# Delta-rule layers: the output projection spread over the stage, rows cleared first, the second stage's inversion in one piece

**Trace summary.** One profiled execution on the slowest core, in us unless ns is written; L12 is line 12 of the kernel. 1 busy time (PEld: TensorE's weight loads), 2 busy tenths in 40 slices (PEclk: granted clock), 3 DMA queues, 4 the chain that ended last, 5 costly groups with the idle time before them and its releaser, 6 DMA issues. The chain is left out here.

```text
span 2837.3 us, 42760 instructions
## 1 busy us (share of the span) xinstructions
PE 2342.2 (83%) x15946; PEld 1380.7 (49%) x15946; DVE 1906.5 (67%) x4350; ACT 1232.0 (43%) x2009; POOL 648.4 (23%) x612
## 2 busy tenths in 40 slices
PE   5756888887767999995999999879599999986698
PEld 2232333333233444433777777644377777764443
DVE  2345777778845777766888888722688888871332
ACT  4555666566633222243444444335244444432332
POOL 0003777777720000002122121100222111200000
PEclk9877899899888999997998889889698899987699
DMA  1000000000010000000222222210122222221000
GB/s 36 0 10 1 0 0 1 0 1 0 1 45 0 0 1 0 0 28 23 51 52 46 46 46 46 46 27 1 28 52 46 46 46 46 49 43 29 0 0 30
DMA packets 280815, 65.81 MB, mean 23 GB/s; under 512 B 272970, under 2 KB 274467, under 8 KB 280227
## 3 DMA queue, kind: packets, MB, share of 16 engines
q1 hardware_dynamic: 280610, 63.09, 11.1%
HBM read 44.20 MB, written 18.86 MB: 22 GB/s over the span
## 5 line engine op out<-in xcount | busy, mean ns | idle before, releaser
L1002 POOL TENSOR_TENSOR ma_hc<-ma_state,ma_c 128x508 f32<-128x508 f32 x256 | 297.6, 1188 | 220.0 <-DVE ma_state L1102 139.6
L2185 DVE TENSOR_TENSOR fw_lane_x<-fw_lane_x,fw_lane_p 128x126 f32<-128x126 f32 (+22 forms) x992 | 298.8, 301 | 25.7
L2192 DVE TENSOR_TENSOR fw_lane_p<-fw_lane_a,fw_lane_x 128x126 f32<-128x126 f32 (+22 forms) x992 | 272.0, 274 | 33.2 <-DMA fw_lane_a<-fw_a_dram 7.7
L847 PE MATMUL ma_ps_y<-ma_hc,const 128*128 128x508 f32 x480 | 227.5, 605 | 0.1
L1207 ACT ACTIVATE ex_sig<-ex_gate,ex_gate_scaled 128x508 f32<-128x508 f32 x128 | 87.6, 684 | 275.2 <-PE ex_gate L1177 275.2
L1102 DVE TENSOR_TENSOR_SCAN ma_state<-ma_da,ma_ps_dbx 128x510 f32<-128x510 f32 x176 | 203.6, 1197 | 0.4
L2036 ACT ACTIVATE fw_u_new<-fw_p 64x512 f32<-64x512 f32 x128 | 75.7, 591 | 215.1 <-PE fw_p L1891 176.4
L1767 PE MATMUL fw_p<-fw_w,xn 128*127 128x512 f32 (+1 forms) x384 | 142.4, 516 | 30.6 <-POOL fw_x_t L1714 21.0
L1089 DVE TENSOR_TENSOR ma_ps_dbx<-ma_ps_b,ma_dtx 128x508 f32<-128x508 f32 x176 | 112.4, 684 | 71.9 <-PE ma_ps_b L821 71.4
L1710 POOL MEMSET fw_k_rows<- 128x512 f32 x4 | 2.1, 526 | 667.7 <-POOLq L81 667.7
L1726 POOL TENSOR_TENSOR fw_kb_first<-fw_k_rows,fw_kb_scale 127x512 f32<-127x512 f32 x32 | 33.4, 1043 | 500.2 <-DVE fw_kb_scale L2143 500.2
(11 more groups left out here) (319 smaller groups left out, 5146.8 us busy)
## 6 DMA issues: line engine op xcount, KB each, us to landing
fw_lane_a<-fw_a_dram SPq DMA_DIRECT2D x64, 256.0 KB, 3.7
fw_a_dram<-fw_a_t SPq DMA_DIRECT2D x128, 64.0 KB, 1.9
fw_x_dram<-fw_lane_x SPq DMA_DIRECT2D x64, 128.0 KB, 2.9
fw_x_rows<-fw_x_dram SPq DMA_DIRECT2D x128, 64.0 KB, 2.1
fw_x_t<-fw_x_dram SPq DMA_DIRECT2D x128, 64.0 KB, 2.1
x_in<-in_x SPq DMA_DIRECT2D x4, 512.0 KB
ex_gate_up<-in_gate_up SPq DMA_DIRECT2D x1, 2048.0 KB
out<-h SPq DMA_DIRECT2D x1, 2032.0 KB, 6.2
```

The source lines that it names most:

```text
L847: pe.matmul(y_sum[h][:, 0:W2], k.ident, hc[(2 * n + h) % 8][:, :], start=False, stop=n == DS - 1).then_inc(s["y_add"], 2 if n - 1 in PAIRE ...
L1002: pool.tensor_tensor(two(hc[m % 8][:, :]), state[m % 4][:, :, 1:L + 1], two(c_kept[n % 4][:, :]), ALU.mult).then_inc(s["hc"], 1)
L2185: dve.tensor_tensor(below, below, p, ALU.add).then_inc(inverted[j], 1)
L2192: dve.tensor_tensor(p, lane_a[1 - par][:, j:j + 1, j + 1:BLOCK].to_broadcast(shape), lane_x[1 - par][:, 0:shape[1], j:j + 1].to_broadcast( ...
```

**Old kernel.**

- median of three runs: 2841.8 us
- profiled execution: 2839.13 us, its span 2837.3 us
- TensorE (PE) busy: 2342.2 us, 83% of the span
- VectorE (DVE) busy: 1906.5 us, 67%
- ScalarE (ACT) busy: 1232.0 us, 43%
- GpSimd (POOL) busy: 648.4 us, 23%
- granted TensorE clock, mean: 0.887
- first delta-rule layer: its clearing begins at 1287.10 us

**Computes.**

```python
def delta_rule(q, k, v, beta):
    def step(W, inp):
        qt, kt, vt, bt = inp
        wk = jnp.einsum('bhde,bhe->bhd', W, kt)
        v_new = bt * (vt - wk)
        W = W + jnp.einsum('bhd,bhe->bhde', v_new, kt)
        out = jnp.einsum('bhde,bhe->bhd', W, qt)
        return (W, out)
    W0 = jnp.zeros((bsz, H, D, D), dtype=q.dtype)      # H = 8 heads, D = 64
    _, outs = jax.lax.scan(step, W0, (q, k, v, beta))
    return outs

def fast_ff(x, ln_g, ln_b, slow_w, out_w):
    h = layer_norm(x, ln_g, ln_b)
    qkvb = jnp.einsum('sbi,oi->sbo', h, slow_w).reshape(slen, bsz, H, 3 * D + 1)
    q, k, v, beta = jnp.split(qkvb, [D, 2 * D, 3 * D], axis=-1)
    q, k, beta = softmax(q), softmax(k), sigmoid(beta)
    attn = delta_rule(q, k, v, beta)
    return x + jnp.einsum('sbd,od->sbo', attn.reshape(slen, bsz, H * D), out_w)

out = fast_ff(out, ..., fw_slow_w[0], fw_out_w[0])
out = ffn(out, ...)
out = fast_ff(out, ..., fw_slow_w[1], fw_out_w[1])
```

**Patch.** GpSimd clears the key and query rows first and signals; the rest is cleared behind them, with a second signal. TensorE no longer waits for the clearing at its start, but before its first transposition of scaled rows, for both signals; VectorE still waits for one. In the second stage (b = 1) VectorE does the whole preparation first and then all half-steps of the inversion in one piece. The output projection's four products are placed two before the first transposition, one behind it, and one behind the block products below the diagonal, with its signal behind the last. Two waits ahead of the block products change places.

```diff
         @block.gpsimd
         def _(pool):
-            for u in chunks:
-                for t in (k_rows[u], q_rows[u], rhs[u]):
-                    pool.memset(t[:, :, :], 0.0)
-            for t in (*kb_first, kb_last):
+            for t in (*k_rows, *q_rows):
+                ins = pool.memset(t[:, :, :], 0.0)
+            ins.then_inc(cleared, 1)
+            for t in (*kb_first, kb_last, *rhs):
                 pool.memset(t[:, :, :], 0.0)
             pool.memset(state[:, :, :, :], 0.0)
             pool.memset(x_t[:, :, :, :, :], 0.0).then_inc(cleared, 1)
-            pool.wait_ge(cleared, 1)
+            pool.wait_ge(cleared, 2)
...
         @block.tensor
         def _(pe):
             pe.wait_ge(loaded, n_loaded)
-            pe.wait_ge(cleared, 1)
...
                     pe.wait_ge(s[free], count)
+                    if name == "kb" and u == 0:
+                        pe.wait_ge(cleared, 2)
                     pe.wait_ge(s[ready], c + u + 1)
...
                     settle()
+                    pe.wait_ge(s["out_t"], outputs_before)
                     pe.wait_ge(s["x_turned"], batches)
-                    pe.wait_ge(s["out_t"], outputs_before)
...
-                def project_out():
+                def project_out(first, last):
 
                     if b < 3:
                         return
                     pe.wait_ge(s["out_t"], c - 4)
-                    for p in range(NP):
+                    for p in range(first, last):
                         mm = pe.matmul(bank[:, PROJECT, 0:L], w_out[:, p, :], out_t[:, p, :],
                                        start=p == 0, stop=p == NP - 1)
-                    mm.then_inc(s["projected"], 1)
+                    if last == NP:
+                        mm.then_inc(s["projected"], 1)
...
                 project_v(0)
-                project_out()
+                project_out(0, 2)
                 turn("kb", 0, kb_first[b % 3], TURN_KB[0], "kb", "beta_exp", b + 1)
+                project_out(2, 3)
                 below_blocks()
+                project_out(3, 4)
                 turn("k", 0, k_rows[0], TURN_K[0], "rows_k", "shift_k", c + 1)
                 corner_blocks()
...
+                if b == 1:
+                    for u in chunks:
+                        maximum("k", u)
+                        shift("k", u)
+                    dve.wait_ge(s["beta_exp"], b + 1)
+                    dve.tensor_scalar(beta[:, :, :, :], beta[:, :, :, :], 1.0, None, ALU.add)\
+                        .then_inc(s["beta_one"], 1)
+                    sums("k", 0)
+                    dve.wait_ge(s["beta_one"], b + 1)
+                    dve.reciprocal(beta[:, :, :, :], beta[:, :, :, :]).then_inc(s["beta"], 1)
+                    inverse_sums("k", 0)
+                    maximum("q", 0)
+                    scale_kb(0)
+                    shift("q", 0)
+                    sums("k", 1)
+                    inverse_sums("k", 1)
+                    maximum("q", 1)
+                    scale_kb(1)
+                    shift("q", 1)
+                    sums("q", 0)
+                    inverse_sums("q", 0)
+                    sums("q", 1)
+                    inverse_sums("q", 1)
+                    go_on(0, 2 * BLOCK - 2)
+                    for u in chunks:
+                        mask_qk(u, 0)
+                        mask_qk(u, 1)
+                    return
```

**Estimate beforehand.** Inside the two delta-rule layers TensorE and VectorE were taken to bound each other stage by stage, behind a short serial start-up. From 2841.8 us, 13 us of start-up gain and zero for the rest gave 2829 us, range 2820 to 2837.

**After the run.** Run time stayed within half a per cent, down by 0.26%.

The changed kernel took 2832.61 us (median of 12 runs, 2826.32 to 2836.45) against 2838.07 us before (12 runs, 2834.03 to 2845.19). The ratio is 0.9974 with a 95% interval of 0.9963 to 0.9985: 7 us faster, between 4 and 11 (ratio times 2838; the two medians by themselves differ by 5.5 us). The time lies inside the predicted range; the gain is about half of the 13 us that the prediction summed.

What follows compares the result with a forecast made beforehand.

Steps and rivals of the forecast that it cites:

- Start-up: Start of both delta-rule layers: projections run beside the clearing, first scaled rows 6 to 7 us earlier each, about 13 us.
- The second stage's inversion in one piece: Second stage of each layer: inversion starts behind the last query-row exponential, ends about when it did; plus or minus 1 us.
- VectorE's 3 us wait for the transferred blocks: Second stage: this 2.95 us wait was to go, since VectorE prepares rows meanwhile.
- The spread of the output products: Twelve-odd steady stages: TensorE arrives otherwise but finishes no earlier, since VectorE's order sets its waits; zero, a few microseconds of risk.
- the delayed addition: About 30 stages: VectorE's addition, or the late inversion, delayed some 0.6 us each, 18 us in all, ending at 2847 us.

**Why the prediction was right, and which term was mis-sized.**

The main cause of the gain is that TensorE no longer waits for GpSimd's clearing at the start of the two delta-rule layers. The clearing order alone made the kernel 11.6 us faster (ratio 0.9959, 0.9944 to 0.9974); the whole change made it 7 us faster (0.9974, 0.9963 to 0.9985), because its spread of the output products gave some 4 us back (without the spread the ratio was 0.9958).

*Start-up, forecast 13 us, right and a little high.* The forecast was that the 6.6 us chain from the first projection to the first scaled rows would run beside the clearing, 6 to 7 us earlier in each layer. The first scaled rows came 13.60 us behind the first clearing before and 7.76 after, 5.84 us earlier; in every kernel with the new clearing order and in both layers it was 7.75 to 7.77. Twice 5.84 is 11.7 us, which is what the clearing order alone gained. The missing 1 us a layer is VectorE's: the chain took 7.57 us instead of 6.56, since an operation of 127x16 elements took 1.65 us instead of 0.16, and a sum 1.57 instead of 0.68, while GpSimd cleared the last, largest tile. The Trainium skill, page "GPSIMD Engine Reference", section Specifications, has GpSimd's SBUF interfaces shared with VectorE, with contention for those VectorE instructions that run in a 2-port mode or have two inputs in SBUF. The first of the two durations agrees with such contention, while the sum may only have stood behind that operation; no run shows in which mode the two instructions ran.

*The second stage's inversion in one piece, forecast nothing within 1 us a layer, not contradicted.* By itself it measured 0.9998 (0.9985 to 1.001), an interval wider than the forecast. VectorE's 3 us wait for the transferred blocks became a 3.09 us wait for the last exponential of the query rows.

*The spread of the output products, forecast zero with a few microseconds of risk, right in the steady stages as far as can be seen and too low at the layers' ends.* In the steady stages the sizes fit: a stage at the full granted clock took 32.74 us before and 32.71 after. TensorE's short waits joined into one longer wait: in the twelve stages between 1400 and 1800 us its wait for GpSimd's rows grew from 7.9 to 18.3 us, while those ahead of the corner products and of the block products shrank from 8.2 and 7.1 to 2.4 and 2.8; together 23.2 us before and 23.5 after. But in the stages that no longer prepare a sequence TensorE's list is nearly empty ahead of the block products: it waits for the transposed blocks. Before, all four output products were made in that wait, at no cost. After, the fourth stood behind the block products, and VectorE's addition stood waiting for it 2.87 and 3.25 us in the first layer's two such stages. TensorE's corner products wait for that addition: in all three traces with the spread in these stages they started 4.53 us behind the transposition of the blocks (once 4.30), in all five without it 4.05 to 4.11.

From the last preparing stage's copy of the unit blocks to the layer's last addition the three traces with the spread in these stages took 83.5 to 86.2 us, mean 85.1; the five without it 82.4 to 84.8, mean 83.1: 2.0 us a layer, 4 us in all. Alone, the spread made the kernel 7 us slower (1.0025, 1.0013 to 1.0037).

Only about half of the 2.0 us is shown to be that delay. VectorE took most of its standing back, since its next wait, for TensorE's joined products, shrank from 5.51 to 3.02 us. The corner products' 0.48 and 0.47 us make the 0.95 us by which the last addition of the first layer came later. The rest of the mean comes with a lower clock: these stretches had a mean granted clock of 0.74 to 0.78 with the spread and 0.76 to 0.79 without. The last wait shows it: it took 6.09 us with TensorE at the full clock, and up to 8.72 with the clock at a mean of 0.67, in three of the six stretches with the spread and two of the ten without. The kernel before had one of each:

```profile
1892.56 0.42 DVE L2174 TENSOR_TENSOR r<-fw_p,r 128x254 f32<-128x254 f32 x1 [6.09 <-PE fw_p L1959]
...
2598.54 0.42 DVE L2174 TENSOR_TENSOR r<-fw_p,r 128x254 f32<-128x254 f32 x1 [8.72 <-PE fw_p L1959]
```

Whether the spread itself brings the lower clock there is not shown.

The prediction had named the delayed addition as its risk, and looked for it in about 30 stages at 0.6 us each; it came in two stages of each layer, at about 3 us of waiting, of which about 0.5 us a stage reached the end.

*Where the range was lucky.* The sum started from 2841.8 us, the median of three runs; over twelve the kernel before took 2838.07. The start 3.7 us too high hid half of what the gain fell short of, so that the time missed by 3.6 us, while the medians' gain of 5.5 us missed the 13 by 7.5.

*What fell.* The first explanation of the shortfall was the clock in the steady stages: with the spread, steady stages at a mean granted clock of 0.86 took 35.9 us beside others at 1.00 with 32.7, where before most had 0.90 and 34.1. The pattern is real: 35.6 us or more took 20 of the 78 steady stages with the spread, and 4 of the 130 without, though one of the six layers with it had only one. But the sum does not change. Over the thirteen steady stages of a layer the three kernels with the spread there averaged 440.4 us (six layers), the five without it 440.8 (ten layers).

*What stays open.* The split of the spread's cost rests on differences of 2 to 6 us between kernels whose own intervals are 3 to 4 us wide to each side; the average over four kernels and the traces of the last stages point to the last stages, and a cost or gain of some 3 us in the steady stages is not excluded.

**What to carry to other kernels.**

Look at the start and the end of a software pipeline by themselves: a piece of work that fills a wait in the steady stages may stand behind a longer wait in stages where half of the list is empty, and there all that waits for it is held up. When an engine waits at the start of a phase for another to clear tiles, wait where the cleared tile is first used, and clear in the order of first use; here that alone was the whole gain. Follow a new wait to the end before pricing it: here about 3 us of standing cost about 0.5, since a later wait took the rest back. Test the parts of a joint change alone: of these three one gained everything, one nothing that could be measured, and one cost a third of the gain.

**What the runs showed of the hardware.**

While GpSimd cleared a 128x2048 tile (1.80 us), two VectorE instructions on other tiles that began in its course ended only with it: 1.65 us for 127x16 elements instead of 0.16, and 1.57 for a sum instead of 0.68, nearly the same in both layers. Not all suffer: a VectorE subtraction that reads TensorE's results (fw_p) took 0.69 us beside the clearings as it did without them. The same contention is in the steady stages before the change. A VectorE half-step of 128x115 elements took 1.02 us where it began in the course of a GpSimd multiplication; elsewhere it took 0.28:

```profile
1461.29 1.04 POOL L1732 TENSOR_TENSOR fw_q_rows<-fw_q_rows,fw_total_q 127x512 f32<-127x512 f32 x1 [2.49 <-DVE fw_total_q L2137]
...
1461.44 1.02 DVE L2185 TENSOR_TENSOR fw_lane_x<-fw_lane_x,fw_lane_p 128x115 f32<-128x115 f32 x1
```

So work that is moved beside GpSimd's can cost time.

TensorE's granted clock can keep a pattern from stage to stage: before, the mean was 0.90 in most stages, of 34.1 us; with the same work in slightly other places most stages were 32.7 us at 1.00 or 35.9 at 0.86. Single executions of one kernel differed by up to 10 us (2826.32 to 2836.45 us after the change), so a profile of one execution, here 12 us ahead, can overstate a change of 7.
